# A conditioned attention layer in two stages: latents, keys, values and Q of pairs of sequences, then attention with the output projection, both projections by seven block products

## The diff under test

The work of 16 pairs of sequences replaces the work of 32 single ones.

In the first stage, each pair's activations are a 2 x 2 matrix of blocks (two sequences by two halves of the 1024 rows) and the Q weights another one (two halves by two halves). Q is made of seven block products, each of four k-tiles with three matmuls of 512 columns, in place of eight. POOL forms four sums of activation blocks, DVE forms four sums of weight blocks at the start, and three of the partial results are copied from PSUM (snap) and added again by DVE. The latents of a pair are made directly as latents by tokens, with the weights as the stationary operand and 256 columns, so that the two transposes of a sequence fall away. Q, and the high and low parts of keys and values, go to DRAM. Piece by piece this stage also forms, splits and stores to DRAM the seven blocks of the output weights.

In the second stage, the seven blocks of the output weights are loaded (seven times a high and a low part of 128 x 2048 float32, 1 MB each), and each sequence's Q, keys and values are read back. Its attention is done with the output projection of earlier pairs between the parts of attention, 42 matmuls a sequence. ACT and POOL split the seven left operands of a pair, POOL forms four sums of y blocks, and DVE adds each of the seven products into the residual in SBUF.

The core of the diff:

```diff
-        w_hi = sb("w_hi", [P, KD, D], F32R)
-        w_lo = sb("w_lo", [P, KD, D], F32R)
+        w_hi = [sb(f"w_hi{n}", [P, HALF, BANK], F32R) for n in range(PRODUCTS)]
+        w_lo = [sb(f"w_lo{n}", [P, HALF, BANK], F32R) for n in range(PRODUCTS)]
...
+A11_B11, A12_B21, S1_T1, S2_T2, S4_B22, S3_T3, A22_T4 = range(7)
+BANK_OF = (0, 2, 1, 0, 1, 0, 0)
+            def block_product(n, slot, acc, ks):
+                last = None
+                for k in ks:
+                    last = passes(acc[:], (a_hi[:, slot, k, :], a_lo[:, slot, k, :]),
+                                  (w_hi[n][:, k, :], w_lo[n][:, k, :]), k == 0, k == HALF - 1, n in ADDS)
+                return last
...
+            def rest_of_pair(p):
+                q_block(p, S1_T1)
+                k_transposes(p.seq(0))
+                q_block(p, S2_T2)
+                q_block(p, S4_B22)
+                q_block(p, S3_T3)
+                kv(p.seq(1))
+                q_block(p, A22_T4)
+
+            def head_of_pair(p):
+                latent(p, 0)
+                k_transposes(p.moved(-1).seq(1))
+                latent(p, 1)
+                q_block(p, A11_B11)
+                q_block(p, A12_B21)
+                kv(p.seq(0))
...
 # second stage, TensorE: fill(n) is n k-tiles (3 n matmuls) of the output projection
             def step(s):
+                prob_transposes(old, 2)
+                scores(s, 0)
+                fill(1)
+                q_transposes(s, 1)
+                weighted_values(old, 1)
+                fill(1)
+                scores(s, 1)
+                fill(1)
+                prob_transposes(old, 3)
+                fill(1)
+                scores(s, 2)
+                weighted_values(old, 2)
+                fill(2)
+                scores(s, 3)
+                weighted_values(old, 3)
+                fill(2)
+                prob_transposes(s, 0)
+                fill(2)
+                prob_transposes(s, 1)
+                fill(2)
+                weighted_values(s, 0)
+                q_transposes(nxt, 0)
+                fill(2)
...
 # second stage, ScalarE
             def step(s):
+                if not even:
+                    left_high(p, S2_T2)
+                pt_high(old, 2)
+                exps(s, 0)
+                qt_high(s, 1)
+                correction(old, 1)
+                left_high(p, A11_B11 if even else S4_B22)
+                exps(s, 1)
+                pt_high(old, 3)
+                if not even:
+                    left_high(p, S3_T3)
+                correction(old, 2)
+                exps(s, 2)
+                if even:
+                    left_high(p, A12_B21)
+                correction(old, 3)
+                exps(s, 3)
+                pt_high(s, 0)
+                left_high(p, S1_T1 if even else A22_T4)
+                pt_high(s, 1)
+                correction(s, 0)
+                qt_high(nxt, 0)
...
 # between the stages, the DMA queue
+            load_wo(A11_B11)
+            store_q(LAST, 0)
+            load_wo(A12_B21)
+            store_kv(LAST.seq(0))
+            load_wo(S1_T1)
+            load_v(s1)
+            store_q(LAST, 1)
+            load_wo(S2_T2)
+            store_q(LAST, 2)
+            load_q(s1)
+            load_wo(S4_B22)
+            load_wo(S3_T3)
+            load_wo(A22_T4)
+            store_q(LAST, 3)
+            store_kv(LAST.seq(1))
...
+            load_kt(s1)
```

More of the change, by code:

```diff
@@ L62, in index, with a, pair @@
     @property
     def index(self):
-        return self.half * 2 + self.par
+        return self.body * 4 + self.i
+    @property
+    def a(self):
+        return self.i % 2
+    @property
+    def pair(self):
+        return Pair(self.body, self.i // 2)
     @property
     def exists(self):
[L69 to L75, removed]
@@ new lines, with __init__, index, exists @@
+class Pair:
+    def __init__(self, body, j):
+        self.body, self.j = body, j
+    @property
+    def index(self):
+        return self.body * 2 + self.j
+    @property
+    def exists(self):
+        return not isinstance(self.body, int) or 0 <= self.index < B // 2
+    @property
+    def first(self):
+        return isinstance(self.body, int) and self.index == 0
+    def moved(self, n):
+        j = self.j + n
+        return Pair(self.body + j // 2 if j // 2 else self.body, j % 2)
+    def seq(self, a):
+        return Seq(self.body, 2 * self.j + a)
+    def count(self, per, k):
+        return self.body * (2 * per) + (self.j * per + k)
+    def turns(self, k):
+        return self.body * k + k
@@ L187, in build @@
+        x_res = [over(f"x_res{q}", [P, 2, 2, BANK], at + (1 + q) * 4 * BANK * 4) for q in range(2)]
+        assert at + 12 * BANK * 4 <= place["modul"]
+        bank = [ctx.enter_context(nc.psum_tensor(f"bank{i}", [P, BANK], F32)) for i in range(8)]
+        ps_lat, ps_kv, ps_tr, ps_rot, ps_krot = bank[3], bank[4], bank[5], bank[6], bank[7]
+        ps_s, ps_y, ps_pt = (bank[3], bank[7]), bank[4], bank[6]
+        ps_ada, ps_turn = (bank[4], bank[7]), (bank[5], bank[6])
         const_loaded = sem("const_loaded")
@@ new lines, in _ @@
+            store_q(LAST, 1)
[7 more added lines that the diff above has]
+            store_kv(LAST.seq(1))
+            sp.wait_ge(kv_stored, 16 * B)
+            for j in range(2):
+                sp.wait_ge(q_stored[j], 16 * B)
+            load_residual(Pair(0, 0))
+            load_residual(Pair(0, 1))
+            load_kt(s1)
+            def step(s):
+                p = s.pair
+                load_q(s.moved(1))
+                if s.a == 0:
+                    if not p.first:
+                        store_rows(p.moved(-2), 1)
+                        if not (isinstance(p.body, int) and p.index < 2):
+                            load_residual(p)
+                load_kt(s.moved(1))
+                load_v(s.moved(1))
+                if s.a == 1:
+                    store_rows(p.moved(-1), 0)
@@ L452, in _, with combine @@
+            for i in range(1, 4):
+                step(Seq(0, i))
+            with sp.Fori(1, N_BODIES - 1) as body:
+                for i in range(4):
+                    step(Seq(body, i))
+            for i in range(4):
+                step(Seq(N_BODIES - 1, i))
+            store_rows(LAST.moved(-1), 1)
+            store_rows(LAST, 0)
+            store_rows(LAST, 1)
+            for j in range(2):
+                sp.wait_ge(out_stored[j], 16 * B // 2)
         @block.gpsimd
         def _(pool):
+            def combine(dst, a, b, op):
+                return pool.tensor_tensor(dst, a, b, op)
@@ new lines, in head_of_pair @@
+            def head_of_pair(p):
[5 more added lines that the diff above has]
+                kv(p.seq(0))
+            rest_of_pair(first)
+            head_of_pair(Pair(0, 1))
+            rest_of_pair(Pair(0, 1))
+            with pe.Fori(1, N_BODIES - 1) as body:
+                for j in range(2):
+                    head_of_pair(Pair(body, j))
+                    rest_of_pair(Pair(body, j))
@@ new lines, in _, with q_transposes @@
+            head_of_pair(LAST.moved(-1))
+            rest_of_pair(LAST.moved(-1))
+            head_of_pair(LAST)
+            @of_existing
+            def q_transposes(s, c):
+                pe.wait_ge(qi_loaded, s.count(16, 16))
+                if isinstance(s.body, int) and s.index < 2 and c == 0:
+                    pe.wait_ge(kt_split, B - 1 + s.index)
+                wait(pe, qt_split, s.count(QC, c))
+                transposes(ps_tr, [q_in[:, c, j * P:(j + 1) * P] for j in range(QT)]).then_inc(qt_done, 1)
@@ new lines, in step, with fill @@
+            def step(s):
+                old, nxt = s.moved(-1), s.moved(1)
+                if s.a == 0:
+                    before, now = s.pair.moved(-2), s.pair.moved(-1)
+                    parts = [(before, n, k) for n in (S3_T3, A22_T4) for k in range(HALF)]
+                    parts += [(now, A11_B11, k) for k in range(HALF)] + [(now, A12_B21, k) for k in range(2)]
+                else:
+                    now = s.pair.moved(-1)
+                    parts = [(now, A12_B21, k) for k in range(2, HALF)]
+                    parts += [(now, n, k) for n in (S1_T1, S2_T2, S4_B22) for k in range(HALF)]
+                parts = iter(parts)
+                def fill(count):
+                    for _ in range(count):
+                        p, n, k = next(parts)
+                        o_part(p, n, [k])
@@ new lines, in _ @@
+            q_block(LAST, S3_T3)
+            kv(LAST.seq(1))
+            q_block(LAST, A22_T4)
+            pe.wait_ge(qt_split, QC)
+            k_transposes(LAST.seq(1))
+            scores(s0, 1)
+            scores(s0, 2)
+            scores(s0, 3)
+            pe.wait_ge(q_roped, 2 * B)
+            prob_transposes(s0, 0)
+            q_transposes(s1, 0)
+            prob_transposes(s0, 1)
+            pe.wait_ge(v_split, B)
+            weighted_values(s0, 0)
+            for i in range(1, 4):
+                step(Seq(0, i))
```

(192 more changed lines are left out.)

1735 lines of the change are left out of this document (950 added, 785 removed).

## The computation

```python
# B=32 sequences, T=128 tokens, D=1024, 16 heads of 64, 4 key/value heads, latent 256, all float32
proj = t_emb @ W_ada.T + b_ada
scale, shift = proj[:, :C], proj[:, C:]
h = (x - mu) * rsqrt(var + LN_EPS)
h = h * (1.0 + scale[:, None, :]) + shift[:, None, :]
q = (h @ Wq.T).reshape(B, T, N_HEADS, HEAD_DIM).transpose(0, 2, 1, 3)
c_kv = h @ Wkd.T
k = (c_kv @ Wku.T)...            # 4 heads
v = (c_kv @ Wvu.T)...
q = q * cos + _rotate_half(q) * sin
k = k * cos + _rotate_half(k) * sin
scores = einsum('bhtd,bhsd->bhts', q, k_exp) / sqrt(HEAD_DIM)
attn = softmax(scores, axis=-1)
y = einsum('bhts,bhsd->bhtd', attn, v_exp)
out = x + y.transpose(0, 2, 1, 3).reshape(B, T, C) @ Wo.T
```

## The kernel as it stood

| what | value |
|---|---|
| time, median of 3 | 1164.82 us (1164.29 to 1165.24) |
| profiled execution, its own time | 1164.76 us |
| its span in the trace | 1163.0 us |
| PE busy | 1126.6 us (97%) |
| DVE busy | 681.3 us (59%) |
| ACT busy | 644.3 us (55%) |
| POOL busy | 398.3 us (34%) |
| granted TensorE clock, mean | 0.99 |
| HBM read, written | 89.92 MB, 33.59 MB |

### Profiler output for the unedited kernel

How to read it: one execution, slowest core, us unless ns; L and a number is a source line. 1 busy time by engine, 2 the same in 40 slices (tenths; PEclk the granted TensorE clock), 3 DMA queues, 4 the chain that set the end, 5 groups by cost and what they waited for, 6 DMA issues and landing times.

```text
span 1163.0 us, 19570 instructions
## 1 busy us (share of the span) xinstructions
PE 1126.6 (97%) x6256; PEld 956.4 (82%) x6256; DVE 681.3 (59%) x1330; ACT 644.3 (55%) x2034; POOL 398.3 (34%) x300
## 2 busy tenths in 40 slices
PE   5699999999999999999999999998999999999998
PEld 2588888888888888888888888887888888888887
DVE  1577777777777777777777777779422122122121
ACT  1477788778877887788778886876211101101000
POOL 2344554455455545554545454535000000000000
PEclk9789999999999999999999999999999999999999
DMA  8816222322223311322322122122334443443442
GB/s 333 280 43 170 81 78 59 71 87 77 59 62 96 77 59 60 98 77 59 59 99 77 59 59 99 41 92 73 109 146 161 162 162 117 154 154 116 162 145 89
DMA packets 40344, 123.84 MB, mean 106 GB/s; under 512 B 9216, under 2 KB 13440, under 8 KB 38144
## 3 DMA queue, kind: packets, MB, share of 16 engines
q1 hardware_dynamic: 39600, 123.39, 32.5%
q10 hardware_dynamic: 720, 0.14, 0.1%
HBM read 89.92 MB, written 33.59 MB: 106 GB/s over the span
## 4 chain that ended last, share of the span: by engine, by line
PE 76%; ACT 10%; DVE 6%; DMA 4%; issue 3%; ACTq 0%; SPq 0%; POOL 0%; DVEq 0%
PE bank L593 21%; PE bank L546 12%; PE bank L545 12%; PE bank L544 12%; PE bank L552 7%; PE bank L565 7%; ACT probs L896 5%; ACT h L843 2%; ACT y_corr L818 2%; PE bank L649 2%; DMA probs<-w_ada_t 2%; PE bank L650 2%; DVE pt_lo L1031 1%; DVE yt L1169 1%; PE bank L662 1%
## 5 line engine op out<-in xcount | busy, mean ns | idle before, releaser
L544 PE MATMUL bank<-w_hi,h_hi 128*128 128x512 f32 (+1 forms) x576 | 215.1, 373 | 5.5 <-DVE w_lo L1031 5.3
L546 PE MATMUL bank<-w_hi,h_lo 128*128 128x512 f32 (+1 forms) x576 | 217.0, 377 | 0.0
L545 PE MATMUL bank<-w_lo,h_hi 128*128 128x512 f32 (+1 forms) x576 | 216.1, 375 | 0.0
L489 POOL TENSOR_TENSOR probs<-probs,rsum 128x512 f32<-128x512 f32 x128 | 135.3, 1057 | 197.9 <-DVE rsum L1159 197.9
L593 PE MATMUL bank<-w_hi,h_hi 128*128 128x512 f32 x496 | 200.2, 404 | 0.0
L593 PE MATMUL bank<-w_hi,h_lo 128*128 128x512 f32 x496 | 195.5, 394 | 0.0
L593 PE MATMUL bank<-w_lo,h_hi 128*128 128x512 f32 x496 | 194.4, 392 | 0.0
L896 ACT ACTIVATE probs<-bank,negmax 128x128 f32<-128x128 f32 x512 | 181.0, 372 | 8.1 <-DVE negmax L1153 5.7
L818 ACT ACTIVATE h_hi<-h 128x512 fp32r<-128x512 f32 (+1 forms) x80 | 57.4, 718 | 136.9 <-PE bank L546 98.6
L544 PEld LDWEIGHTS bank<-w_hi,h_hi 128*128 128x128 f32 x576 | 109.4, 190 | 26.9 <-DVE w_lo L1031 6.0
L479 POOL TENSOR_TENSOR xt<-xt,stat 128x1024 f32<-128x1024 f32 x32 | 78.0, 2437 | 148.3 <-DMA xt<-x_t 114.4
(11 more groups left out here) (96 smaller groups left out, 2198.2 us busy)
## 6 DMA issues: line engine op xcount, KB each, us to landing
xin<-x_in SPq DMA_DIRECT2D x48, 512.0 KB, 3.3
xt<-x_t SPq DMA_DIRECT2D x32, 512.0 KB, 6.2
y_dram<-yt SPq DMA_DIRECT2D x32, 512.0 KB, 6.7
out<-probs SPq DMA_DIRECT2D x32, 512.0 KB, 3.0
h<-y_dram SPq DMA_DIRECT2D x16, 512.0 KB, 4.5
xt<-y_dram SPq DMA_DIRECT2D x16, 512.0 KB, 4.9
xt<-x_in SPq DMA_DIRECT2D x16, 512.0 KB, 4.2
stat<-stat_dram SPq DMA_DIRECT2D x32, 128.0 KB, 5.4
```

What stands on the lines that cost most here:

```text
L489: pool.tensor_tensor(probs[:, u], probs[:, u], rsum[:, u, :].unsqueeze(2).to_broadcast([P, G, P]), ALU.mult).then_inc(p_ready, 1)
L544: pe.matmul(acc, a_hi, b_hi, start=(n == 0), stop=False)
L545: pe.matmul(acc, a_hi, b_lo, start=False, stop=False)
L546: last = pe.matmul(acc, a_lo, b_hi, start=False, stop=(n == len(pairs) - 1))
```

## Forecast, written ahead of the run

The prediction took TensorE, busy 97% of the span, to bound the kernel: 1164.8 - 96 = about 1069 us, plus 20 (second stage), 18 (passage) and 7 (start) = 1114 us. It predicted 1112 us, range 1085 to 1145.

## Timing with the edit

New time over old: 1.309, so slower.

The changed kernel takes 1525.47 us (median of 4, 1522.51 to 1527.51) against 1165.03 us for the kernel before in the same comparison: a ratio of 1.309, with a 95% interval of 1.307 to 1.312. It is 360 us slower. The profiled execution spans 1524.0 us, against 1163.0 us.

What follows compares the result with a forecast made beforehand.

Steps and rivals of the forecast that it cites:

- TensorE's work goes down: Whole kernel: 384 fewer matmuls of 512 columns, 90 us, and 64 fewer transposes, about 6 us.
- What leaves TensorE comes off the time one for one: Whole kernel: with TensorE busy 97% of the span, 96 us less TensorE work alone gives about 1069 us.
- it should run at TensorE's pace: First stage: ACT, DVE and POOL each need some 20 to 23 us a pair, against 28.6 us of TensorE.
- The second stage was predicted at about 18 us a sequence: Second stage: about 17 us of TensorE work plus 0.5 to 1 us of stall a sequence, some 20 us over 32.
- The rival of the prediction: Second stage: maxima, exponentials, copies and corrections set a 21 us step instead of 18, about 1190 us; chance of slower 0.05.
- the tight loop of exponentials and copies: Second stage: the single PSUM bank for transposed probabilities must be copied and subtracted before the next transposes, 0.5 to 1 us a sequence.
- The passage between the stages: Between the stages: 14.7 MB of output weights take 44 us, the second sequence's keys queue behind them; 18 us lost.
- The start: Before the first pair: seven split blocks and four sums of weights stand in front, about 7 us more.

## Looking back

### Why the prediction was wrong

The prediction was 1112 us (its own terms add up to 1114), from 96 us of TensorE work saved and 45 us given back. The measured time is 1525 us: a slowdown where a gain was forecast.

- **TensorE's work goes down: right.** The prediction took 384 matmuls of 512 columns and 64 transposes off. The trace has 592 matmuls fewer. The other 144 are no work saved: the kernel before did a part of its projections in 288 matmuls of 256 columns, where 144 of 512 do it now.
- **What leaves TensorE comes off the time one for one, as long as the other engines keep up: this is the step that failed.** Whether they keep up was judged by busy sums. For a pair of the first stage ACT, DVE and POOL were counted at 20 to 23 us against 28.6 us of TensorE, and "it should run at TensorE's pace" was concluded. The sums were about right (17, 22 and 23 us a pair in the trace from 200 to 600 us), but a pair took 43.2 us. Over the 15 pairs after the first that is 15 x 14.6 = 219 us, more than half of the 413 us between prediction and measurement. The prediction put this term at nothing.
- **The main cause is that engines and queue wait for each other in rings that TensorE is not in, and the largest one that a run shows is the order of the one DMA queue in the first stage.** SyncE issues the load of the rows of x only after it has waited for ACT's modulation, for the round trip of the statistics through DRAM (the 1 KB store alone takes about 5 us) and, in turn, for the low part of a piece of the output weights; the modulation stands in ACT's order behind the statistics made from those rows. This makes a ring of about 43 us a pair. Issuing only these loads earlier, with the same work and traffic, brought the kernel from 1525.5 to 1434.7 us and a pair from 43.2 to 36.5 us: 91 us of the 360 us that the change costs. With keys before results in the second stage, and five of the seven weight blocks later, it came to 1385.4 us, and with a better order of ACT's copies in the second stage to 1359.7 us: 166 us from orders alone, with the same work. The kernel before has the same engines and a similar queue, but its step also held attention, so one sequence took 23.7 us (322 recorded matmuls of Q, 48 a sequence, in 159 us); that the queue's round trips fitted into that is an argument, not a run. The change puts two sequences' preparation, the stores of Q, keys and values, and the output weights' pieces into a stage whose TensorE work is 28.6 us a pair, 14.3 us a sequence.
- **The second stage was predicted at about 18 us a sequence; it took 21.8 us.** That is about 120 us over 32 sequences. The rival of the prediction had it nearly right with 21 us, but put the whole kernel at about 1190 us (3 us more in 32 sequences make about 1210), since it too let the first stage run at TensorE's pace. The terms that were missing, as far as runs show: the keys stood behind the results in the queue (loading them first took 0.9 us a sequence off), and POOL's sums of y blocks stood in ACT's order (moving ACT's copy behind the attention's own took another 0.8 us off). The remaining 20.1 us, against 17 us of TensorE work, are not broken down by a run; the tight loop of exponentials and copies that the prediction named may be the rest, but no run isolates it.
- **The passage between the stages was put at 18 us.** The two holes in TensorE's timeline that belong to it are 17.5 and 17.9 us. The mechanism (transfers queued behind 14.7 MB of weights) was right and half of the size was missed: not only the keys of the second sequence, also the last pair's stores of keys and values stood behind the weights. Loading five blocks later shortened the passage from 117 to 97 us. It took the second hole away and left the first at 17.3 us.
- **The start was put at 7 us.** In the first 150 us TensorE is busy 68 us, against 125 us before, with waits of 19.1 and 11.4 us. TensorE is 57 us less busy there, which is taken here as an estimate of what the start cost. It was not tried on its own.
- **The forming of the output weights** was not in the sum as a cost of time. Leaving it out gained 60 us in the changed kernel's order (1465.5 us) and 45 us with the three changes of the queue's order (1340.4 us). These two kernels do less work and are no versions of the layer. This gain is a part of the terms above, mostly of the first stage, and not beside them.

The first stage, the second, the passage and the start make 219 + 120 + 17 + 50 = 406 us by this estimate, of the 413 us that were missed.

What stays open is the rest of the first stage. After the rows of x came early, a pair still took 36.5 us, and 34.7 us without the output weights' pieces. The statistics' round trip was held for the cause; storing them earlier made the kernel 14 us slower with the pieces (1399.0 us against 1385.4 us) and left it the same without (1339.8 us against 1340.4 us). But that move put the queue's wait for DVE ahead of the load of the transposed rows, so it does not rule the queue out. In the trace of the kernel that took 1339.8 us TensorE waits 4.5 us a pair for an operand from POOL, which first waits for the next transposed rows and normalizes them for 5.3 us; these rows are held back by the queue's order and by their single buffer at about the same time. That is read from the trace and not shown. Even the best kernel made here that does all the work, 1359.7 us, is 17% slower than the one before: whether seven block products can pay off in this arrangement at all stays open.

On DMA, the Trainium skill, in "DMA: Bandwidth & Descriptors", section "Anatomy of one DMA — SWDGE (gpsimd) path", says that waits on semaphores happen on the issuing sequencer before a transfer is dispatched, not in the DMA engines. The trace agrees for SyncE's queue: its own waits, 87.8 us for ACT and 82.7 us for the statistics' store between 200 and 600 us, held up loads of x behind them that needed neither.

### What to carry to other kernels

Busy sums below the bottleneck's time say that a stage can run at its pace, not that it will. When a change shortens the bottleneck's work per step, follow every engine's written order once round the step, the DMA queue's too, with the time from issue to landing of each transfer, and look for a ring that leaves the bottleneck out. In a queue that waits in order, put loads ahead of waits that they don't depend on; and in an engine that does, put the stage that waits for a slow helper behind those that others are waiting for.

### What the runs showed of the hardware that was not expected

TensorE's busy time did not fall with its work: 1129.6 us for 5664 matmuls after, 1126.6 us for 6256 before. After waits the granted clock is lower, and the same matmul counts for more busy time. TensorE in the changed kernel after 19.14 us of idling:

```profile
113.81 0.77 PE L796 MATMUL bank<-w_hi,a_hi 128*128 128x512 f32 x1 [19.14 <-issue]
114.37 0.63 PE L796 MATMUL bank<-w_lo,a_hi 128*128 128x512 f32 x1
114.80 0.63 PE L796 MATMUL bank<-w_hi,a_lo 128*128 128x512 f32 x1
...
120.17 0.40 PE L796 MATMUL bank<-wkv_hi,ckvt_hi 128*128 128x512 f32 x1
120.41 0.39 PE L796 MATMUL bank<-wkv_lo,ckvt_hi 128*128 128x512 f32 x1
```

A matmul of 512 columns has a pitch of 0.43 us after the wait (the 1.2 GHz level) and 0.24 us at 120.17 us (the 2.4 GHz level); the mean granted clock from 100 to 150 us is 0.63. The Trainium skill, in "TensorE: Matmul & The Clock Gate", section "What's actually happening", says that the throttled clock is the default and activity releases it; this trace agrees. Orders alone changed the busy time too: in the kernel with the changed orders of the queue and of ACT it fell to 1108.3 us with the same matmuls, with less idling and a mean granted clock of 0.942 instead of 0.903.

The store of the statistics, 1 KB, took a median of 5.3 us from issue to landing in the changed kernel, longer than the loads of 256 to 512 KB that every sequence has (medians of 2.7 to 4.6 us). The Trainium skill, in "DMA: Bandwidth & Descriptors", section "Anatomy of one DMA — SWDGE (gpsimd) path", gives a fixed cost of about 2.0 us per transfer for transfers that GpSimd issues, most of it the receipt of the write, and the section "Latency and other measured facts" calls HBM, the chip's DRAM, the slowest target. The transfers here are issued by SyncE, and the time measured is more than twice that figure; the cause can't be told apart here.
